# Expert stage of a graph and mixture-of-experts kernel: the second layer's low half moved from GpSimd to VectorE, GpSimd left with the gathers

## The chip, the cores and the metric
One Trainium2 chip, one core. The metric is the time of the whole kernel on the device in microseconds, the median of several runs. All times below are microseconds unless marked ns.

## The reference
A graph part comes first: 3125 nodes with 256 features, layer-normalised, three rounds of a sparse product over 50000 edges with a normalisation each, and the mean added to the input. A mixture of experts follows, and that is the part that the change touches:

```python
gate_logits = x @ gate_w + gate_b
topk_vals, topk_idx = jax.lax.top_k(gate_logits, K)
topk_w = jax.nn.softmax(topk_vals, axis=-1)
h = jax.nn.relu(jnp.einsum('bsh,ehf->bsef', x, w1) + b1)
expert_out = jnp.einsum('bsef,efh->bseh', h, w2) + b2
sel = jnp.take_along_axis(expert_out, topk_idx[:, :, :, None], axis=2)
moe = jnp.sum(topk_w[..., None] * sel, axis=2)
```

There are 16 experts, each token goes to K = 2 of them, the hidden width is F = 512 and the feature width D = 256. The result is normalised once more and added to x.

## The kernel before, in words
The kernel runs phases one after the other, each a block with its own program for each engine: tables, the building of a matrix, three rounds of products (`phase_rounds`), routing (`phase_route`), experts (`phase_experts`), and the combination (`phase_combine`). All engines meet between blocks.

Routing sorts the 6250 (token, expert) pairs by expert into 40 tiles of 256 rows (MT = 40, TB = 256). It leaves the token number of each row (`routes.token`, 128 x 80), the expert of each tile (`routes.expert`) and the first layer's bias of each tile (`routes.b1`).

In `phase_experts` the weights of all experts are loaded once into SBUF by SyncE (L1297). Each float32 operand of a product is split in two parts of the type fp32r, a high part (rounded) and a low part (the rest), and a product is three matmuls: high x high, high x low, low x high. Each tile t goes through these steps, with two buffers (u = t % 2) of every tile:

- GpSimd, `collect` (L1313 and on): waits until the transposes of tile t - 2 are done, copies the tile's two columns of token numbers (L1320), does a one-column add on itself (L1323), which the gathers stand behind, and issues two gathers of 128 rows (L1325).
- TensorE, `turn`: four transposes of the gathered rows into PSUM (L1473).
- ScalarE and VectorE split: `w_high` (L1363) and `x_high` (L1369) on ScalarE, `w_low` (L1422) and `x_low` (L1427) on VectorE. The weights of the tile's expert are split anew for each tile, one 128 x 1024 operation per layer.
- TensorE, `first`: 24 matmuls into `ps_h` (L1488).
- ScalarE, `hidden`: bias and relu into `hid`, four operations (L1380).
- VectorE: the rounding `hid_high` (L1435). GpSimd, `low`: the rest `hid_low` (L1335).
- TensorE, `second`: 24 matmuls into `ps_o` (L1505).
- VectorE, `result`: the bias of the second layer is added into `y_t`, two operations (L1443). ScalarE issues the store of the tile (L1385) and the load of that bias (L1392).

The order of the work is written out by hand, and each engine executes its own in that order. In `run(t)` TensorE turns tile t + 1, does the first layer of t and the second layer of t - 1. ScalarE splits the second layer's weights of t and the first layer's of t + 1, rounds the tokens of t + 1, does the hidden tile of t, stores t - 2 and loads the bias of t. VectorE does the low parts of the same weights and tokens, the rounding of the hidden tile of t, and the result of t - 1. GpSimd gathers three tiles ahead of the low half that it does next. Every use of an expert's weights or bias on ScalarE and VectorE begins with `expert_of`, a load of the expert's number into a register (L1287): two a tile on VectorE, three on ScalarE.

`phase_combine` gathers the two results of each token with 50 indirect DMAs of GpSimd (L1595) while VectorE mixes and normalises groups of rows (L1654 and on).

Of the kernel before, what the change touches and what calls it, by code (L numbers as in the profile page):

```python
# [18 lines left out]
F32 = mybir.dt.float32  # L19
# [3 lines left out]
U32 = mybir.dt.uint32  # L23
# [4 lines left out]
P = 128  # L28
# [1170 lines left out]
def phase_experts(nc, s, routes, w1, w2, b2, y_dram, ys_dram):  # L1199


    with ExitStack() as ctx:
# [13 lines left out]
        x_t = sb("x_t", [P, 2, HALVES, D])  # L1216
        token_t = sb("token_t", [P, 2, HALVES], U32)
        go_tile = sb("go_tile_e", [P, 1])
        x_high = sb("x_high", [P, 2, KD, TB], F32R)
# [18 lines left out]

        token_ready = sem("token_ready")
        go = sem("collect_may_start")  # L1240
        w_high_ready = [sem(f"w{n}_high_ready") for n in (1, 2)]
# [43 lines left out]

        def expert_of(eng, t):
            return eng.value_load(routes.expert[0:1, one(t)], min_val=0, max_val=s.E - 1)  # L1287

# [17 lines left out]
        @block.gpsimd  # L1306
        def _(pool):
            g = nc.gpsimd
            g.memset(ones[:], 1.0).then_inc(tabs, 1)
            pool.wait_ge(tabs, 1)  # L1310
            g.affine_select(out=ident[:], in_=ones[:], pattern=[[1, P]], compare_op=ALU.is_equal,
                            fill=0.0, base=0, channel_multiplier=-1).then_inc(tabs, 1)

            def collect(t, u):


                if late(t, 2):
                    pool.wait_ge(x_turned, t - 1)
                two = slice(t * HALVES, (t + 1) * HALVES) if isinstance(t, int) else bass.DynSlice(t * HALVES, HALVES)
                g.tensor_copy(token_t[:, u, :], routes.token[:, two]).then_inc(token_ready, 1)  # L1320
                pool.wait_ge(token_ready, t + 1)
                pool.wait_ge(go, t + 1)
                g.tensor_tensor(go_tile[:], go_tile[:], go_tile[:], ALU.add).then_inc(go, 1)  # L1323
                for h in range(HALVES):
                    g.indirect_dma_start(  # L1325
                        out=x_t[:, u, h, :], out_offset=None, in_=y_dram,
                        in_offset=bass.IndirectOffsetOnAxis(ap=token_t[:, u, h:h + 1], axis=0),
                    ).then_inc(x_loaded[u], 16)

            def low(t, u):  # L1330

                pool.wait_ge(hid_high_ready, t + 1)
                if late(t, 2):
                    pool.wait_ge(second_done, t - 1)
                g.tensor_tensor(hid_low[:, u, :, :], hid[:, u, :, :], hid_high[:, u, :, :].bitcast(F32),  # L1335
                                ALU.subtract).then_inc(hid_low_ready, 1)

            g.memset(go_tile[:], 0.0).then_inc(go, 1)
            collect(0, 0)
            collect(1, 1)  # L1340
            collect(2, 0)
            for t in range(2):
                collect(t + 3, 1 - t)
                low(t, t)
            with pool.Fori(1, MT // 2 - 2) as j:
                collect(j * 2 + 3, 1)
                low(j * 2, 0)
                collect(j * 2 + 4, 0)
                low(j * 2 + 1, 1)
            collect(MT - 1, 1)  # L1350
            for t in range(MT - 4, MT):
                low(t, t % 2)

        @block.scalar
        def _(act):
            a = nc.scalar

            def weights(n, t, u):
                e = expert_of(act, t)
                act.wait_ge(w_loaded, e * 32 + 32)  # L1360
                if late(t, 2):
                    act.wait_ge((first_done, second_done)[n], t - 1)
                a.activation(w_high[n][:, u, :], of_expert(w_raw[n], e), ACT.Copy).then_inc(w_high_ready[n], 1)  # L1363
# [23 lines left out]

            def load_b2(t, u):
                e = expert_of(act, t)
                if late(t, 2):  # L1390
                    act.wait_ge(y_ready, (t - 1) * HALVES)
                act.dma_start(b2_t[:, u, :], b2[bass.DynSlice(e, 1), :].broadcast_to([P, D])).then_inc(b2_loaded[u], 16)  # L1392

            def run(t, u):
                if there(t):
                    weights(1, t, u)
                if there(t + 1):
                    weights(0, t + 1, 1 - u)
                    tokens(t + 1, 1 - u)
# [4 lines left out]
                if there(t):  # L1404
                    load_b2(t, u)

            weights(0, 0, 0)
            tokens(0, 0)
# [7 lines left out]
        def _(dve):  # L1416
            v = nc.vector

            def weights(n, t, u):
                e = expert_of(dve, t)  # L1420
                dve.wait_ge(w_high_ready[n], t + 1)
# [8 lines left out]
            def hidden(t, u):  # L1430
                dve.wait_ge(hid_ready, (t + 1) * KF)
                if late(t, 2):
                    dve.wait_ge(second_done, t - 1)
                    dve.wait_ge(hid_low_ready, t - 1)
                v.tensor_copy(hid_high[:, u, :, :], hid[:, u, :, :]).then_inc(hid_high_ready, 1)  # L1435

            def result(t, u):
# [7 lines left out]
            def run(t, u):  # L1445
                if there(t):
                    weights(1, t, u)
                if there(t + 1):
                    weights(0, t + 1, 1 - u)
                    tokens(t + 1, 1 - u)  # L1450
# [4 lines left out]

            weights(0, 0, 0)
            tokens(0, 0)
# [278 lines left out]
```

## Time and profile before

| | before |
|---|---|
| median of 3 runs | 1659.64 (1659.26 to 1660.94) |
| the profiled execution | 1658.17 |
| its span | 1656.4 |
| TensorE busy | 1271.4 (77%) |
| VectorE busy | 1214.1 (73%) |
| ScalarE busy | 731.2 (44%) |
| GpSimd busy | 370.8 (22%) |

The span is the time from the first to the last instruction of one profiled execution; the time of the same execution has 1.77 around it. A busy share is an average over all phases. The experts' stage lasts from about 1256.5 to 1563.8, and nearly all of GpSimd's busy time lies there and behind it. A matmul's end is modelled, and matmuls overlap, so the distance between two starts tells more than a duration.

### The profile page before, as it was taken

What the parts mean: (1) busy time and instruction counts of PE and PEld (TensorE: products, weight loads), DVE (VectorE), ACT (ScalarE), POOL (GpSimd) and SP (SyncE); (2) the same over time, 40 slices, a digit from 0 to 9 for tenths busy, and PEclk for the clock granted to TensorE, in tenths of its full rate; (3) what the DMA queues carried; (4) which work ended last, traced back from release to release, by engine and by line L of the source; (5) the groups of instructions that cost most, each with busy time, mean ns of one, the idle gap of its engine ahead of it and who ended that gap; (6) DMA issues with size and microseconds to landing.
All of it is one profiled execution on the core that took longest, in us unless ns stands there. A gap on an engine that the chain in (4) does not pass through costs nothing. (4 is left out here: it accounts for less than half of the span.)

```text
span 1656.4 us, 30925 instructions
## 1 busy us (share of the span) xinstructions
PE 1271.4 (77%) x9151; PEld 1132.9 (68%) x9153; DVE 1214.1 (73%) x2034; ACT 731.2 (44%) x1401; POOL 370.8 (22%) x324
## 2 busy tenths in 40 slices
PE   4466776767739999999999999999346888888500
PEld 1466666666628888888888888888345888888500
DVE  8899999999828556756656565655763999999466
ACT  2233333333325455645556555444323555556211
POOL 2200000000000000000000000000704999999474
PEclk9789888888869999999999999999556999999855
DMA  2166766666676666656666566564124873333463
GB/s 92 52 174 175 181 179 174 178 173 180 175 238 187 197 185 185 186 168 191 184 185 185 168 178 191 178 197 128 62 98 140 265 220 89 92 91 92 118 214 111
DMA packets 229026, 267.32 MB, mean 161 GB/s; under 512 B 16061, under 2 KB 172356, under 8 KB 228960
## 3 DMA queue, kind: packets, MB, share of 16 engines
q1 hardware_dynamic: 205696, 234.01, 49.6%
q0 software_dynamic: 6624, 16.90, 3.7%
q10 hardware_dynamic: 16640, 15.73, 3.1%
q14 instruction: 50, 0.41, 0.1%
q8 instruction: 16, 0.26, 0.1%
HBM read 175.51 MB, written 91.07 MB: 161 GB/s over the span
## 5 line engine op out<-in xcount | busy, mean ns | idle before, releaser
L830 PE MATMUL ps_rows<-h_both,a_high 128*128 (+1 forms) x1875 | 507.2, 398 | 36.6 <-DVE a_low L710 31.3
L710 DVE TENSOR_TENSOR a_low<-a_raw,a_high 128x640 fp32r<-128x640 f32 x375 | 305.9, 824 | 235.7 <-ACT a_high L640 232.7
L640 ACT ACTIVATE a_high<-a_raw 128x640 fp32r<-128x640 f32 x375 | 274.9, 742 | 293.5 <-PE ps_rows L833 278.5
L830 PEld LDWEIGHTS ps_rows<-h_both,a_high 128*128 128x128 f32 x1875 | 331.2, 191 | 94.5 <-issue 31.7
L523 PE MATMUL ps_w<-lo_hot,key_w 128*128 128x160 bf16 x2736 | 259.9, 264 | 56.8 <-DVE key_w L459 56.6
L833 PEld LDWEIGHTS ps_rows<-h_both,a_low 128*128 128x128 f32 x1875 | 276.1, 191 | 32.9
L523 PEld LDWEIGHTS ps_w<-lo_hot,key_w 128*128 128x128 bf16 x2736 | 244.4, 112 | 63.1 <-issue 62.3
L833 PE MATMUL ps_rows<-h_both,a_low 128*128 (+1 forms) x1875 | 284.8, 283 | 0.0
L432 ACT ACTIVATE win<-ps_w 128x480 f32<-128x480 f32 x304 | 148.9, 576 | 261.9 <-PE ps_w L523 139.4
L1422 DVE TENSOR_TENSOR w_low<-w_raw,w_high 128x1024 fp32r<-128x1024 f32 x80 | 186.8, 2372 | 30.7 <-ACT w_high L1363 30.7
L459 DVE TENSOR_TENSOR key_w<-key_hot,tab_marks 128x1536 bf16<-128x1536 bf16 x228 | 208.9, 951 | 0.0
L976 POOL MEMSET all_ones<- 128x800 f32 x1 | 0.8, 765 | 696.4 <-POOLq L537 696.4
L1363 ACT ACTIVATE w_high<-w_raw 128x1024 fp32r x80 | 80.5, 1053 | 99.3 <-PE ps_o L1505 85.2
L1505 PE MATMUL ps_o<-w_high,hid_high 128*128 128x256 f32 x320 | 94.3, 295 | 36.3 <-POOL hid_low L1335 36.3
L1335 POOL TENSOR_TENSOR hid_low<-hid,hid_high 128x1024 fp32r<-128x1024 f32 x40 | 95.7, 2393 | 14.0 <-DVE hid_high L1435 13.2
L627 POOL MEMSET x<- 128x256 f32 x1 | 0.3, 312 | 421.4 <-POOLq L338 421.4
L1488 PE MATMUL ps_h<-x_high,w_high 128*128 128x256 f32 x320 | 93.1, 291 | 0.0
L451 DVE TENSOR_TENSOR key_hot<-key_tab,tab_marks 128x1536 bf16<-128x1536 bf16 x76 | 72.8, 958 | 24.9 <-issue 17.8
L1505 PEld LDWEIGHTS ps_o<-w_high,hid_high 128*128 128x128 f32 x320 | 60.9, 190 | 43.8 <-issue 37.6
L1505 PE MATMUL ps_o<-w_high,hid_low 128*128 128x256 f32 x320 | 90.4, 282 | 0.0
L1505 PE MATMUL ps_o<-w_low,hid_high 128*128 128x256 f32 x320 | 90.4, 282 | 0.0
L1488 PE MATMUL ps_h<-x_low,w_high 128*128 128x256 f32 x320 | 89.6, 280 | 0.0
(226 smaller groups left out, 1635.9 us busy)
## 6 DMA issues: line engine op xcount, KB each, us to landing
a_raw<-a SPq DMA_DIRECT2D x375, 320.0 KB, 3.1
a<-win SPq DMA_DIRECT2D x380, 180.0 KB
w_raw<-in_L_ffn_w SPq DMA_DIRECT2D x32, 512.0 KB, 5.0
results_sorted<-y_t ACTq DMA_DIRECT2D x40, 256.0 KB, 2.1
b_t<-in_L_ffn_b ACTq DMA_DIRECT2D x40, 128.0 KB, 3.1
hf<-in_x SPq DMA_DIRECT2D x1, 3072.0 KB
x<-in_x SPq DMA_DIRECT2D x1, 3072.0 KB
tokens<-hf SPq DMA_DIRECT2D x4, 768.0 KB
```

Of the source, the lines that this page charges most:

```text
L432: ins = nc.scalar.activation(win[:, i, bank * WIDE:(bank + 1) * WIDE], ps_w[:, i % 2, bank * 512:bank * 512 + WIDE], ACT.Copy)
L459: v.tensor_tensor(key_w[:, u, k, :, :, :], key_hot[:, u, :, :, :], mark(b, 2 + k, P), ALU.mult).then_inc(hot_ready, 1)
L523: ins = mm(ps_w[:, u, bass.DynSlice(places[j], LO)], key_w[:, u, k, j // 2, :, j % 2], lo_hot[:, u, j // 2, :, j % 2], start=False, stop=F ...
L640: a.activation(a_high[:, u, :], a_raw[:, u, :], ACT.Copy).then_inc(high_split, 1)
L710: v.tensor_tensor(a_low[:, u, :], a_raw[:, u, :], a_high[:, u, :].bitcast(F32), ALU.subtract).then_inc(low_split, 1)
L830: nc.tensor.matmul(ps[:, banks[w][r], :], a_high[:, u, r * P:(r + 1) * P], both, start=first, stop=False, skip_group_check=True)
L833: ins = nc.tensor.matmul(ps[:, banks[w][r], 0:D], a_low[:, u, r * P:(r + 1) * P], upper, start=False, stop=last, skip_group_check=True)
L1335: g.tensor_tensor(hid_low[:, u, :, :], hid[:, u, :, :], hid_high[:, u, :, :].bitcast(F32), ALU.subtract).then_inc(hid_low_ready, 1)
L1363: a.activation(w_high[n][:, u, :], of_expert(w_raw[n], e), ACT.Copy).then_inc(w_high_ready[n], 1)
L1422: v.tensor_tensor(w_low[n][:, u, :], of_expert(w_raw[n], e), w_high[n][:, u, :].bitcast(F32), ALU.subtract).then_inc(w_low_ready[n], 1)
L1488: ins = mm(ps_h[:, u, f, :], w[0][:, u, at], x[:, u, k, :], start=(n == 0), stop=(n == 3 * KD - 1))
L1505: ins = mm(ps_o[:, u, half, :], h[:, u, f, tokens], w[1][:, u, at], start=(n == 0), stop=(n == 3 * KF - 1))
```

## The change
GpSimd's two tiles and the semaphores around the copy and the add go away. Its program becomes a plain row of 80 gathers, whose token numbers are read from `routes.token` itself. The subtraction `hid_low` is issued by VectorE right behind the rounding `hid_high`, for which it waits. One load brings the numbers of the experts of t and t + 1 into registers, on ScalarE and on VectorE, and `weights` and `load_b2` get them as an argument. The core of the diff:

```diff
-        token_t = sb("token_t", [P, 2, HALVES], U32)
-        go_tile = sb("go_tile_e", [P, 1])
...
-        token_ready = sem("token_ready")
-        go = sem("collect_may_start")
...
-        def expert_of(eng, t):
-            return eng.value_load(routes.expert[0:1, one(t)], min_val=0, max_val=s.E - 1)
+        def experts_of(engine, t, n):
+
+            at = slice(t, t + n) if isinstance(t, int) else bass.DynSlice(t, n)
+            _, values = nc.values_load_multi_w_load_instructions(
+                routes.expert[0:1, at], engines=[engine], min_val=0, max_val=s.E - 1)
+            return values
...
-            def collect(t, u):
-
-
-                if late(t, 2):
+            for t in range(MT):
+                if t >= 2:
                     pool.wait_ge(x_turned, t - 1)
-                two = slice(t * HALVES, (t + 1) * HALVES) if isinstance(t, int) else bass.DynSlice(t * HALVES, HALVES)
-                g.tensor_copy(token_t[:, u, :], routes.token[:, two]).then_inc(token_ready, 1)
-                pool.wait_ge(token_ready, t + 1)
-                pool.wait_ge(go, t + 1)
-                g.tensor_tensor(go_tile[:], go_tile[:], go_tile[:], ALU.add).then_inc(go, 1)
                 for h in range(HALVES):
                     g.indirect_dma_start(
-                        out=x_t[:, u, h, :], out_offset=None, in_=y_dram,
-                        in_offset=bass.IndirectOffsetOnAxis(ap=token_t[:, u, h:h + 1], axis=0),
-                    ).then_inc(x_loaded[u], 16)
-
-            def low(t, u):
-
-                pool.wait_ge(hid_high_ready, t + 1)
-                if late(t, 2):
-                    pool.wait_ge(second_done, t - 1)
-                g.tensor_tensor(hid_low[:, u, :, :], hid[:, u, :, :], hid_high[:, u, :, :].bitcast(F32),
-                                ALU.subtract).then_inc(hid_low_ready, 1)
...
+                        out=x_t[:, t % 2, h, :], out_offset=None, in_=y_dram,
+                        in_offset=bass.IndirectOffsetOnAxis(
+                            ap=routes.token[:, t * HALVES + h:t * HALVES + h + 1], axis=0),
+                    ).then_inc(x_loaded[t % 2], 16)
...
             def run(t, u):
                 if there(t):
-                    weights(1, t, u)
+                    now = experts_of(mybir.EngineType.Activation, t, 2 if there(t + 1) else 1)
+                    weights(1, t, u, now[0])
                 if there(t + 1):
-                    weights(0, t + 1, 1 - u)
+                    weights(0, t + 1, 1 - u, now[1])
                     tokens(t + 1, 1 - u)
...
                 v.tensor_copy(hid_high[:, u, :, :], hid[:, u, :, :]).then_inc(hid_high_ready, 1)
+                dve.wait_ge(hid_high_ready, t + 1)
+                v.tensor_tensor(hid_low[:, u, :, :], hid[:, u, :, :], hid_high[:, u, :, :].bitcast(F32),
+                                ALU.subtract).then_inc(hid_low_ready, 1)
```

VectorE's `run` changes in the same way as ScalarE's.

## Rows read from the trace of the kernel before

**Rows 1.** Windows: the last round and the experts' stage; busy time per engine, clock, DMA.

```profile
core 0: us, PE busy (x) PEld busy (x) DVE busy (x) ACT busy (x) POOL busy (x), PEclk, DMA share, GB/s
1130.00:1160.00 30.00, 30.00 (x174) 26.29 (x172) 14.50 (x24) 9.64 (x13) 0.00 (x0) 1.00 0.36 108
1280.00:1550.00 270.00, 237.38 (x1959) 230.28 (x1958) 249.65 (x228) 155.02 (x298) 243.17 (x181) 1.00 0.46 136
```

**Rows 2.** Timeline of GpSimd, one tile: start, duration, engine, line, operation, idle time before.

```profile
1400.86 1.19 POOL L1320 COPY token_t<-r_token 128x2 uint32 x1
1402.13 1.07 POOL L1323 TENSOR_TENSOR go_tile_e<-go_tile_e 128x1 f32<-128x1 f32 x1
1403.34 1.13 POOL L1325 DMA_INDIRECT x_t<-tokens,token_t  x1
1404.78 0.95 POOL L1325 DMA_INDIRECT x_t<-tokens,token_t  x1 [0.31 <-PE ps_x L1473]
1405.75 2.39 POOL L1335 TENSOR_TENSOR hid_low<-hid,hid_high 128x1024 fp32r<-128x1024 f32 x1
```

**Rows 3.** Timeline of VectorE, the same tile.

```profile
1398.34 4.80 DVE L1422 TENSOR_TENSOR w_low<-w_raw,w_high 128x1024 fp32r<-128x1024 f32 x2 [0.55 <-ACT w_high L1363]
1403.06 0.68 DVE L1427 TENSOR_TENSOR x_low<-ps_x,x_high 128x512 fp32r<-128x512 f32 x1
1403.66 0.68 DVE L1435 CAST hid_high<-hid 128x1024 fp32r<-128x1024 f32 x1
1404.26 0.74 DVE L1443 TENSOR_TENSOR y_t<-ps_o,b_t 128x256 f32<-128x256 f32 x2
1405.55 3.69 DVE L1422 TENSOR_TENSOR w_low<-w_raw,w_high 128x1024 fp32r<-128x1024 f32 x1 [0.54 <-ACT w_high L1363]
```

**Rows 4.** Timeline of TensorE, the same tile: first matmuls of both layers, last of the first.

```profile
1401.05 0.38 PE L1505 MATMUL ps_o<-w_high,hid_high 128*128 128x256 f32 x1 [0.98 <-POOL hid_low L1335]
...
1404.35 0.36 PE L1488 MATMUL ps_h<-x_high,w_high 128*128 128x256 f32 x1
...
1407.14 0.28 PE L1488 MATMUL ps_h<-x_high,w_low 128*128 128x256 f32 x1
```

**Rows 5.** Timeline of ScalarE, the same tile: weight copies and the hidden tile.

```profile
1404.34 2.01 ACT L1363 ACTIVATE w_high<-w_raw 128x1024 fp32r x2 [2.60 <-PE ps_o L1505]
...
1407.89 1.20 ACT L1380 ACTIVATE hid<-ps_h,b_t 128x256 f32<-128x256 f32 x3
```

**Rows 6.** Line L1422 (duration ns min/median/max), and two subtractions beside a gather (timeline).

```profile
L1422 DVE TENSOR_TENSOR w_low<-w_raw,w_high x80: 1209/1224/3830, 1263.4 to 1548.7; 128x1024 fp32r<-128x1024 f32 x80
...
1265.92 2.36 DVE L1422 TENSOR_TENSOR w_low<-w_raw,w_high 128x1024 fp32r<-128x1024 f32 x2 [0.62 <-ACT w_high L1363]
1266.36 1.61 POOL L1325 DMA_INDIRECT x_t<-tokens,token_t  x1 [0.30 <-issue]
```

**Rows 7.** Line L1287: the loads of expert numbers in VectorE's queue.

```profile
L1287 DVEq TENSOR_LOAD <-r_expert x80: 298/306/325, 1256.5 to 1547.5; - x80
```

**Rows 8.** Timeline of the stage's start: first copy, first gather, first second layer.

```profile
1257.07 0.18 POOL L1320 COPY token_t<-r_token 128x2 uint32<-128x2 uint32 x1
...
1258.05 1.21 POOL L1325 DMA_INDIRECT x_t<-tokens,token_t  x1 [0.53 <-issue]
...
1278.20 0.38 PE L1505 MATMUL ps_o<-w_high,hid_high 128*128 128x256 f32 x1 [1.73 <-POOL hid_low L1335]
```

**Rows 9.** Line L1325, the gathers: time from issue to landing.

```profile
DMA to landing us min/median/max: 2.7/3.6/6.0
```

**Rows 10.** Timeline of the stage's end: the last two second layers, the last rounding.

```profile
1550.04 0.39 PE L1505 MATMUL ps_o<-w_high,hid_high 128*128 128x256 f32 x1
...
1551.87 0.69 DVE L1435 CAST hid_high<-hid 128x1024 fp32r<-128x1024 f32 x1 [0.80 <-ACT hid L1380]
...
1555.05 0.40 PE L1505 MATMUL ps_o<-w_high,hid_high 128*128 128x256 f32 x1 [1.92 <-POOL hid_low L1335]
```

**Rows 11.** Timeline of the last phase: two-input operations of VectorE beside a gather.

```profile
1625.00 5.63 DVE L1654 SCALAR_TENSOR_TENSOR y_again<-found,r_weight,y_again 128x256 f32<-128x256 f32 x14 [7.43 <-DMA found<-results_sorted,r_place]
...
1627.40 4.05 POOL L1595 DMA_INDIRECT found<-results_sorted,r_place  x1 [0.30 <-issue]
```

More of the change, by code:

```diff
@@ L1312, in _ @@
                             fill=0.0, base=0, channel_multiplier=-1).then_inc(tabs, 1)
-            def collect(t, u):
-                if late(t, 2):
+            for t in range(MT):
+                if t >= 2:
                     pool.wait_ge(x_turned, t - 1)
-                two = slice(t * HALVES, (t + 1) * HALVES) if isinstance(t, int) else bass.DynSlice(t * HALVES, HALVES)
-                g.tensor_copy(token_t[:, u, :], routes.token[:, two]).then_inc(token_ready, 1)
-                pool.wait_ge(token_ready, t + 1)
-                pool.wait_ge(go, t + 1)
-                g.tensor_tensor(go_tile[:], go_tile[:], go_tile[:], ALU.add).then_inc(go, 1)
                 for h in range(HALVES):
                     g.indirect_dma_start(
-                        out=x_t[:, u, h, :], out_offset=None, in_=y_dram,
-                        in_offset=bass.IndirectOffsetOnAxis(ap=token_t[:, u, h:h + 1], axis=0),
-                    ).then_inc(x_loaded[u], 16)
-            def low(t, u):
-                pool.wait_ge(hid_high_ready, t + 1)
-                if late(t, 2):
-                    pool.wait_ge(second_done, t - 1)
-                g.tensor_tensor(hid_low[:, u, :, :], hid[:, u, :, :], hid_high[:, u, :, :].bitcast(F32),
-                                ALU.subtract).then_inc(hid_low_ready, 1)
[L1338 to L1352, printed above, removed]
+                        out=x_t[:, t % 2, h, :], out_offset=None, in_=y_dram,
+                        in_offset=bass.IndirectOffsetOnAxis(
+                            ap=routes.token[:, t * HALVES + h:t * HALVES + h + 1], axis=0),
+                    ).then_inc(x_loaded[t % 2], 16)
         @block.scalar
@@ L1356, in _, with weights @@
             a = nc.scalar
-            def weights(n, t, u):
-                e = expert_of(act, t)
+            def weights(n, t, u, e):
                 act.wait_ge(w_loaded, e * 32 + 32)
@@ L1386, in store, with load_b2 @@
                               y_t[:, u, :, :]).then_inc(y_stored[u], 16)
-            def load_b2(t, u):
-                e = expert_of(act, t)
+            def load_b2(t, u, e):
                 if late(t, 2):
@@ L1404, in run @@
                 if there(t):
-                    load_b2(t, u)
-            weights(0, 0, 0)
+                    load_b2(t, u, now[0])
+            weights(0, 0, 0, experts_of(mybir.EngineType.Activation, 0, 1)[0])
             tokens(0, 0)
@@ L1417, in _, with weights @@
             v = nc.vector
-            def weights(n, t, u):
-                e = expert_of(dve, t)
+            def weights(n, t, u, e):
                 dve.wait_ge(w_high_ready[n], t + 1)
@@ L1446, in run @@
                 if there(t):
-                    weights(1, t, u)
+                    now = experts_of(mybir.EngineType.DVE, t, 2 if there(t + 1) else 1)
+                    weights(1, t, u, now[0])
                 if there(t + 1):
-                    weights(0, t + 1, 1 - u)
+                    weights(0, t + 1, 1 - u, now[1])
                     tokens(t + 1, 1 - u)
@@ L1454, in run @@
                     result(t - 1, 1 - u)
-            weights(0, 0, 0)
+            weights(0, 0, 0, experts_of(mybir.EngineType.DVE, 0, 1)[0])
             tokens(0, 0)
```

## The prediction
> **What bounds the kernel now.** I cut the span into stages and read the experts' stage, the only one the diff touches, by windows. From 1280 to 1550 us three engines are nearly full at once: TensorE is busy 237.4 of 270 us, VectorE 249.7, GpSimd 243.2, at a granted clock of 1.00, that is 2.4 GHz [rows 1]. Shares this close don't say who leads, so I took one tile from the timeline of each engine and looked for the one with no wait in it.
>
> GpSimd has almost none [rows 2]. One round is the copy of the token numbers (1.19), a one-column add (1.07), two gathers (1.13 and 0.95) and the low half of the hidden tile (2.39): 6.73 us, and the gaps bring it to the period. VectorE repeats at 1398.34 and 1405.55, so a tile takes 7.21 us, and it idles 0.54 of them behind ScalarE [rows 3]. TensorE waits 0.98 for GpSimd's low half before each second layer [rows 4]. So GpSimd leads, TensorE follows, and ScalarE's weight copy follows TensorE's second layer [rows 5].
>
> The second thing to see is that VectorE and GpSimd hold each other up. A weight subtraction that starts 0.20 ahead of GpSimd's low half takes 3.69 [rows 2, 3]; two in a row take 2.36 together when GpSimd only runs a gather, and 1.22 is the median of one [rows 6]. The excess, some 2.47, is GpSimd's 2.39 and a little. The other way round, the copy takes 1.19 here and 0.18 where VectorE is idle [rows 2, 8]. The Trainium skill (SBUF — State Buffer, Who interferes with whom) describes an exclusive lock between these two engines, held for a whole instruction; the trace agrees, with 3.69 against 1.22.
>
> **The change, part by part.** *GpSimd* loses the copy, the add and the low half: 4.65 of 6.73 per tile. Its two gathers stay, 2.1 us and gaps of 0.3. They are also issued earlier: today the queue holds them behind the low half and both small operations, some 4.7 us.
>
> *VectorE* gains the low half. Its price is not in the trace on this engine. Lower end: 1.22, for the weight subtraction has the same operation, shape and types. Upper end: 2.4, what GpSimd takes. I take 1.22, the row that is this engine's own. It also waits for its own rounding just ahead (0.68); I put 0.1 on that wait, an estimate: without one the next operation starts 0.08 before the last ends (1403.06 + 0.68 against 1403.66), and that much and a little is lost. Behind it in VectorE's queue stand the result of the tile before, the two weight subtractions and the token subtraction. With the lock gone a tile costs VectorE 0.68 + 0.1 + 1.22 + 0.74 + 2.36 + 0.68 = 5.8 us [rows 3, 6], instead of 7.21 x 249.7 / 270 = 6.67 [rows 1].
>
> *The loads of expert numbers.* VectorE's queue has 80 of them, 0.31 each [rows 7]; two a tile become one that brings two numbers, ScalarE's three become one. The load stands ahead of the weight subtraction, and today VectorE idles there for ScalarE anyway [rows 3], so I cost the saving at nothing. If that cover is gone, a load costs at most 0.5 with its register work, against a slack of 6.2 - 5.8 = 0.4 on VectorE; two numbers in one load I bound by one and by two loads of today.
>
> *TensorE* then has no wait for GpSimd. Its own work sets the period: a second layer starts at 1401.05, then four transposes, the first layer from 1404.35, whose last matmul starts at 1407.14 [rows 4]. One more matmul step, (1407.14 - 1404.35) / 23 = 0.12, and a start-up of 0.02: 6.23 us. Three lines of this cycle need checking. The low half: the first layer ends about 1407.42, ScalarE's hidden tile 1409.09 [rows 5], rounding and low half add 2.0, so 1411.1, and TensorE's next second layer but one wants it at 1407.26 + 6.23 = 1413.5: 2.4 to spare. The weights: ScalarE starts its copies at 1404.34, released by a second layer, and the subtractions follow 1.2 later [rows 3, 5]; with VectorE free about then, both are done a good 2 us ahead of use. The gathers: two buffers, so one may go once the transposes of two tiles earlier are done, and is wanted two periods, 12.4 us, later; 2.5 us on GpSimd and a landing of at most 6.0 [rows 9] fit. What is late next is therefore TensorE itself. That it runs without a pause at full clock is seen in the earlier stage: 30.0 of 30 us at 1.00 [rows 1].
>
> *The sum.* The first second layer starts at 1278.20 [rows 8], that of tile 38 at 1550.04 [rows 10]: 38 intervals, 7.15 on average. At 6.23 they take 236.7 instead of 271.8: **35.1 us off**. At the start TensorE waits 1.73 for the first low half [rows 8]; it gets 1.16 shorter on VectorE, and the first gather no longer stands behind a copy and an add, which now put it 0.98 after the copy's start, of which 0.53 is idle and may stay. I take 0.45 for each of the first two tiles: **2.0 off** in all (bounds 0.5 and 2.5). At the end the last second layer comes 5.01 after that of tile 38; by the rows the rounding begins 1.83 after it, takes 0.69, and 1.22 with two short steps follow: 3.82, **1.2 off**. Nothing else moves: the copy and add are gone with their semaphores, the freed tiles hold nothing, and the queues of SyncE and ScalarE carry the same DMAs. 38.3 in all. The profiled execution took 1658.17 (span 1656.4 and 1.77 around it); so 1619.9. The median of the runs is 1.47 above it: **1621 us**.
>
> **The rivals.** *VectorE leads (1628 to 1647).* If the low half costs more than 1.22, or a load or the wait for its own rounding shows, VectorE's 5.8 passes 6.23. At the upper end of 2.4 it is 7.0, less what overlaps; I take periods of 6.4 to 6.9, which by 38 x (7.15 - period) + 3.2 save 32 to 13 us. For it: the slack is only 0.4. Against: all its terms are rows of this engine in this stage, and three of them ran with a gather beside them.
>
> *The gathers starve, faster still (1643).* In the last stage one gather takes 4.05 us, because VectorE runs 14 two-input operations back to back and it comes through only when they end (1625.00 + 5.63 = 1630.63; the gather ends 1631.45) [rows 11]. After the change VectorE has such operations for 3 x 1.22 + 0.68 = 4.3 us of a tile. If no gather could proceed under any of them, a tile would need 4.3 + 2 x 1.25 = 6.8 on GpSimd: 13.3 + 3.2 = 16.5 us saved. The Trainium skill bears on this from both sides (SBUF — State Buffer, SBUF: two separate sides, and Who interferes with whom): a gather from GpSimd's queue is starved while VectorE copies in its fast mode, but two-input subtractions leave it alone. By the second half the gathers would cost nothing here and the time would stay 1621; the row of 4.05 speaks against that half, the row of 1.13 beside VectorE's rounding against the first.
>
> *The gathers starve, slower (about 1685).* The same place with a higher price: each of the two gathers is held as long as the worst one, 4.05, or nearly. At 3.3 each with a gap of 0.3, GpSimd needs 7.2 a tile and the gain is gone; that is the point from which it decides. At 4.05 it needs 8.7; half way, 7.9, the 38 intervals cost 28.5 more, less 3.2 at the ends: 1685. Against it: the gather beside two weight subtractions took 1.61 and came through between them [rows 6], and the token subtraction and the results read PSUM and leave openings of 1.4 us a tile.
>
> *It does nothing (1657 to 1662).* The weight subtraction's 3.69 could have another cause than GpSimd, in part; if 1.4 of the 2.47 stayed, VectorE would again need 5.8 + 1.4 = 7.2. The pair in 2.36 [rows 6] speaks against it.
>
> **How the numbers follow.** TensorE leads: 0.64. VectorE leads: 0.19. Gathers starve, still faster: 0.07. Gathers starve, slower: 0.06. Nothing: 0.04. A measurement of this kernel tells 0.2%, 3.3 us, from no change. Faster 0.64 + 0.19 + 0.07 = 0.90, same 0.04, slower 0.06. The likeliest case itself goes from a period of 6.05, without any start-up ahead of the two layers, and the best ends (41.8 + 2.5 + 1.2 off: 1614) to one of 6.4 (1628). The range runs from there to the starved but faster case, 1643, and takes in most of the case in which VectorE leads; what is left out is the slower one, nothing, and the ends of two others, some 0.15.
>
> **What would show it.** Right: in 1300 to 1500 a tile every 6.2 us, TensorE without a wait ahead of the second layer; weight subtractions all at 1.2 and the low half at 1.2 on VectorE; VectorE busy 5.6 to 5.9 of a period and idle behind ScalarE; gathers of 1 to 2.5 us and long idle times on GpSimd; the stage some 38 us shorter, all others unchanged. Wrong: TensorE waiting for the tokens (starvation), or for the low halves with VectorE full (VectorE leads); a low half near 2.4; weight subtractions still at 3.7.

## The result

Over eight runs each the median is 1616.89 us after the change (1614.89 to 1623.57) against 1659.01 before (1655.11 to 1665.91): a ratio of 0.9749, 95% interval 0.9729 to 0.9769, which takes 41.6 us off. The prediction was 1621, 38 off.

The two profiled executions took 1658.17 and 1614.21, 43.96 apart. I cut them where SyncE issues the first weight load and where it issues the first load of the last phase; that is the experts' stage. It took 1563.16 - 1256.49 = 306.67 before and, by the rows below, 264.55 after: 42.12 less. The phases ahead of it, whose code is the same, were 2.45 shorter in this execution, the last phase 0.67 longer; neither belongs to the change.

The windows of the kernel after, as in [rows 1]: a stretch in the middle of the stage.

```profile
core 0: us, PE busy (x) PEld busy (x) DVE busy (x) ACT busy (x) POOL busy (x), PEclk, DMA share, GB/s
1280.00:1510.00 230.00, 230.00 (x1948) 230.00 (x1947) 204.96 (x262) 154.75 (x301) 78.58 (x70) 1.00 0.53 159
```

TensorE has no gap left in 230 us. GpSimd fell from 90% busy to 34%, VectorE from 92% to 89%, with the low half added.

The timeline of GpSimd after, over one tile and a little, to be held against [rows 2]:

```profile
1401.59 0.95 POOL L1318 DMA_INDIRECT x_t<-tokens,r_token  x1 [3.26 <-PE ps_x L1445]
1402.85 0.95 POOL L1318 DMA_INDIRECT x_t<-tokens,r_token  x1 [0.30 <-issue]
1407.74 1.10 POOL L1318 DMA_INDIRECT x_t<-tokens,r_token  x1 [3.94 <-PE ps_x L1445]
1409.14 1.49 POOL L1318 DMA_INDIRECT x_t<-tokens,r_token  x1 [0.30 <-issue]
```

Two gathers, then 3 to 4 us of waiting for the transposes that free the buffer. The gather of 1.49 starts while VectorE is in its weight subtractions (1408.60 to 1410.95 in this trace); the one of 1402.85 starts 0.12 ahead of such a pair and takes 0.95, as it does alone. The timeline of VectorE after, against [rows 3]:

```profile
1399.75 0.69 DVE L1403 CAST hid_high<-hid 128x1024 fp32r<-128x1024 f32 x1 [0.50 <-ACT hid L1349]
1400.48 1.23 DVE L1405 TENSOR_TENSOR hid_low<-hid,hid_high 128x1024 fp32r<-128x1024 f32 x1
1401.62 0.75 DVE L1414 TENSOR_TENSOR y_t<-ps_o,b_t 128x256 f32<-128x256 f32 x2
1402.97 2.36 DVE L1390 TENSOR_TENSOR w_low<-w_raw,w_high 128x1024 fp32r<-128x1024 f32 x2 [0.60 <-issue]
1405.24 0.69 DVE L1395 TENSOR_TENSOR x_low<-ps_x,x_high 128x512 fp32r<-128x512 f32 x1
1406.06 0.69 DVE L1403 CAST hid_high<-hid 128x1024 fp32r<-128x1024 f32 x1
```

The low half costs VectorE 1.23, and starts 0.04 after its rounding ends. The pair of weight subtractions is down from 4.80 to 2.36, and over the whole stage no subtraction is held up (line view, min/median/max in ns, as in [rows 6]; then the loads of expert numbers on VectorE's and ScalarE's queues, as in [rows 7]):

```profile
L1390 DVE TENSOR_TENSOR w_low<-w_raw,w_high x80: 1214/1219/1227, 1260.8 to 1506.8; 128x1024 fp32r<-128x1024 f32 x80
...
L1285 ACTq TENSOR_LOAD <-r_expert x41: 485/759/1436, 1254.0 to 1503.7; - x41
L1285 DVEq TENSOR_LOAD <-r_expert x41: 317/526/549, 1254.1 to 1505.5; - x41
```

And the timeline of the stage's corners: of the kernel before, what [rows 8, 10] leave out (the first weight load, the first matmul of tile 0's first layer, the last matmul of the last second layer, the first load of the last phase); then of the kernel after, TensorE's first and last second layers between the corners, as in [rows 4, 8, 10]:

```profile
1256.49 95.10 SPq L1297 DMA_DIRECT2D w_raw<-in_L_ffn_w  x32
...
1268.81 0.56 PE L1488 MATMUL ps_h<-x_high,w_high 128*128 128x256 f32 x1
...
1559.39 0.28 PE L1505 MATMUL ps_o<-w_high,hid_low 128*128 128x256 f32 x1
...
1563.16 0.36 SPq L1576 DMA_DIRECT2D gm<-in_L_ffn_gamma  x1
```

```profile
1254.04 6.61 SPq L1297 DMA_DIRECT2D w_raw<-in_L_ffn_w  x4
...
1265.83 0.56 PE L1460 MATMUL ps_h<-x_high,w_high 128*128 128x256 f32 x1
...
1274.85 0.39 PE L1477 MATMUL ps_o<-w_high,hid_high 128*128 128x256 f32 x1 [0.41 <-DVE hid_low L1405]
...
1401.07 0.36 PE L1460 MATMUL ps_h<-x_high,w_high 128*128 128x256 f32 x1
...
1407.22 0.36 PE L1460 MATMUL ps_h<-x_high,w_high 128*128 128x256 f32 x1
...
1508.08 0.28 PE L1477 MATMUL ps_o<-w_high,hid_high 128*128 128x256 f32 x1
...
1511.95 0.39 PE L1477 MATMUL ps_o<-w_high,hid_high 128*128 128x256 f32 x1 [0.88 <-DVE hid_low L1405]
...
1514.77 0.28 PE L1477 MATMUL ps_o<-w_high,hid_low 128*128 128x256 f32 x1
...
1518.59 0.36 SPq L1548 DMA_DIRECT2D gm<-in_L_ffn_gamma  x1
```

A tile takes 1407.22 - 1401.07 = 6.15. The 42.12 us split by these rows, beside what the prediction gave to each part:

| part of the stage | before | after | gain | predicted |
|---|---|---|---|---|
| start to the first second layer | 21.71 | 20.81 | 0.9 | 2.0 |
| 38 intervals between second layers | 271.84 | 233.23 | 38.6 | 35.1 |
| from that of tile 38 to the last | 5.01 | 3.87 | 1.1 | 1.2 |
| the last one, first to last matmul | 4.34 | 2.82 | 1.5 | 0 |

### The profile page after: what moved, and what is told of

The parts are those of the page before. It is cut to its first block and busy times, and to the rows that moved or that the text cites. A ratio compares the mean times of both kernels' runs of the same rounds, so it can differ in the third digit from the quotient of the medians.

```text
span 1612.5 us, 30448 instructions
## 1 busy us (share of the span) xinstructions
PE 1260.0 (78%) x9151; PEld 1129.9 (70%) x9153; DVE 1172.2 (73%) x2074; ACT 731.2 (45%) x1401; POOL 201.0 (12%) x203
## 5 line engine op out<-in xcount | busy, mean ns | idle before, releaser
L523 PEld LDWEIGHTS ps_w<-lo_hot,key_w 128*128 128x128 bf16 x2736 | 240.8, 111 | 80.9 <-issue 79.8
L1390 DVE TENSOR_TENSOR w_low<-w_raw,w_high 128x1024 fp32r<-128x1024 f32 x80 | 94.3, 1220 | 20.9 <-ACT w_high L1332 12.2
L1318 POOL DMA_INDIRECT x_t<-tokens,r_token x80 | 90.2, 1127 | 145.0 <-PE ps_x L1445 132.3
L1460 PE MATMUL ps_h<-x_high,w_low 128*128 128x256 f32 x320 | 91.4, 286 | 0.0
L1477 PE MATMUL ps_o<-w_high,hid_high 128*128 128x256 f32 x320 | 90.0, 281 | 1.3 <-DVE hid_low L1405 1.3
L453 DVE TENSOR_TENSOR lo_hot<-lo_tab,tab_marks 128x1920 bf16<-128x1920 bf16 x76 | 87.6, 1152 | 0.0
```

Source lines behind the costliest of these rows:

```text
L453: v.tensor_tensor(lo_hot[:, u, :, :, :], tab.lo_tab[:].unsqueeze(1).broadcast_to([P, PAIRS, LO, 2]), mark(b, 1, LO), ALU.is_equal).then_in ...
L523: ins = mm(ps_w[:, u, bass.DynSlice(places[j], LO)], key_w[:, u, k, j // 2, :, j % 2], lo_hot[:, u, j // 2, :, j % 2], start=False, stop=F ...
L1318: g.indirect_dma_start(out=x_t[:, t % 2, h, :], out_offset=None, in_=y_dram, in_offset=bass.IndirectOffsetOnAxis(ap=routes.token[:, t * HA ...
L1390: v.tensor_tensor(w_low[n][:, u, :], of_expert(w_raw[n], e), w_high[n][:, u, :].bitcast(F32), ALU.subtract).then_inc(w_low_ready[n], 1)
L1460: ins = mm(ps_h[:, u, f, :], w[0][:, u, at], x[:, u, k, :], start=(n == 0), stop=(n == 3 * KD - 1))
L1477: ins = mm(ps_o[:, u, half, :], h[:, u, f, tokens], w[1][:, u, at], start=(n == 0), stop=(n == 3 * KF - 1))
```

## The experiments

The theory: GpSimd's round of 7.2 us set the pace, VectorE stood close behind with 2.4 us a tile lost to the lock, TensorE leads afterwards. Beside each median stands the experts' stage of the profiled execution, cut as above, since the phases around it move by some us from run to run. The kernel before, run beside them, had medians of 1656 to 1658.

### One part of the change at a time

**The low half alone.** GpSimd keeps its copies and adds:

```diff
             def collect(t, u):
...
-            def low(t, u):
...
                 v.tensor_copy(hid_high[:, u, :, :], hid[:, u, :, :]).then_inc(hid_high_ready, 1)
+                dve.wait_ge(hid_high_ready, t + 1)
+                v.tensor_tensor(hid_low[:, u, :, :], hid[:, u, :, :], hid_high[:, u, :, :].bitcast(F32),
+                                ALU.subtract).then_inc(hid_low_ready, 1)
```

> The kernel before with one part of the change: the low half of the hidden tile goes to VectorE, GpSimd keeps its copies, its adds and its gathers, and the loads of expert numbers stay three and two a tile. Theory (GpSimd's chain of 7.2 us a tile led, then TensorE at 6.15): GpSimd is left with 1.19 + 1.07 + 1.13 + 0.95 and gaps, some 4.8 a tile, so TensorE leads here too, at 6.15 a tile: 38 to 42 us under the kernel before. Rival (the copies and adds are what cost, since they lock VectorE or are locked out by it): a period of 6.6 or more, a gain of 20 us or less.

Measured: 1611.8 us, ratio to before 0.9718 (0.9689 to 0.9748); stage 262.3. The whole gain, from this part. With the low half gone from GpSimd the copy takes 0.25 in the median (0.99 at most) and the add 0.19 (they were 1.19 and 1.07 in [rows 2]): they had been waiting, not working. The stage is even 2.3 shorter than with the whole change, 2.0 of it in the 38 intervals (231.2 against 233.2), with TensorE busy without a gap in both; why its matmuls follow each other a little faster here stays open, and the intervals of the two ratios overlap.

**The copies and adds alone.** The gathers read the token numbers in place, the low half stays on GpSimd, whose program is written out tile by tile instead of as a loop (a run below shows that this alone changes nothing):

```diff
-                g.tensor_copy(token_t[:, u, :], routes.token[:, two]).then_inc(token_ready, 1)
-                pool.wait_ge(token_ready, t + 1)
-                pool.wait_ge(go, t + 1)
-                g.tensor_tensor(go_tile[:], go_tile[:], go_tile[:], ALU.add).then_inc(go, 1)
...
+            for t in range(MT):
+                if t + 3 < MT:
+                    collect(t + 3, (t + 3) % 2)
+                low(t, t % 2)
```

> The kernel before with the other part: copies and adds gone, gathers in a plain row, the low half stays on GpSimd. GpSimd then needs 2.39 + 1.13 + 0.95 and gaps, some 5.1 a tile. Theory (GpSimd's chain led, and behind it stands VectorE, which its low half locks out for 2.4 a tile): the period falls from 7.15 to VectorE's 6.7 or so, half way to TensorE's 6.15: 13 to 24 us under the kernel before, weight subtractions still at 3.6 for one of two. Rival A (only the length of GpSimd's chain counts, the lock costs nothing): 6.15 a tile, 38 us under it. Rival B (VectorE with its lock led all along): 7.1 a tile, within 4 us of it.

Measured: 1617.1 us, ratio 0.9751 (0.9732 to 0.977); stage 265.8. The whole gain again. My half-way value fell, rival A's number holds. GpSimd's and VectorE's timelines of this kernel say why the lock costs so little here:

```profile
1398.86 2.40 POOL L1325 TENSOR_TENSOR hid_low<-hid,hid_high 128x1024 fp32r<-128x1024 f32 x1 [0.64 <-DVE hid_high L1416]
1401.41 1.76 POOL L1314 DMA_INDIRECT x_t<-tokens,r_token  x1 [0.15 <-issue]
1403.48 0.94 POOL L1314 DMA_INDIRECT x_t<-tokens,r_token  x1 [0.31 <-issue]
```

```profile
1399.15 0.76 DVE L1424 TENSOR_TENSOR y_t<-ps_o,b_t 128x256 f32<-128x256 f32 x2 [0.38 <-PE ps_o L1486]
1400.45 3.02 DVE L1403 TENSOR_TENSOR w_low<-w_raw,w_high 128x1024 fp32r<-128x1024 f32 x2 [0.54 <-ACT w_high L1344]
1403.40 0.68 DVE L1408 TENSOR_TENSOR x_low<-ps_x,x_high 128x512 fp32r<-128x512 f32 x1
```

GpSimd now has 0.64 of idle time in a round, so it starts its low half as soon as the rounding is done, 1.6 us ahead of the weight subtractions and beside the result, which reads PSUM and isn't held up (0.76 for its two operations, 0.74 in [rows 3]). The pair takes 3.02, not 4.80. What the lock costs isn't a fixed price: it depends on what the other engine has in hand while the low half runs.

**The loads alone.**

```diff
-                    weights(1, t, u)
+                    now = experts_of(mybir.EngineType.DVE, t, 2 if there(t + 1) else 1)
+                    weights(1, t, u, now[0])
```

> The kernel before with the loads alone: two numbers in one load, one load a tile on ScalarE and on VectorE. Theory (the loads lie beside waits for TensorE): within 4 us of the kernel before. Rival (the queue work of 0.45 to 0.5 per load is on the path): 0.5 to 1 us a tile, 18 to 38 us under it.

Measured: 1656.6 us, ratio 0.9997 (0.9986 to 1.0007); stage 307.0. Nothing, as costed.

So the parts don't add up: each of two gives all, the third nothing. Either cut takes GpSimd's round under what TensorE needs, and there the period stays: 6.14 with the whole change, 6.09 with the low half alone, 6.14 with the copies alone (38 intervals each).

### Why the round was 7.2

**A setting instead of the add.** GpSimd's program is written out tile by tile in both of these kernels; in the first the add becomes an operation that reads no SBUF:

```diff
-                g.tensor_tensor(go_tile[:], go_tile[:], go_tile[:], ALU.add).then_inc(go, 1)
+                g.memset(go_tile[:], 0.0).then_inc(go, 1)
```

> The kernel before, GpSimd's program written out tile by tile instead of as a loop, and its one-column add made a setting of the same column to zero, which writes SBUF and reads none; copy, gathers, low half and all waits stay. Theory (the chain of 7.2 a tile is not work but waits for the lock: the add has 0.19 of work and waits 0.9 for VectorE's second weight subtraction): the wait goes, the chain falls to 6.2 or less, TensorE leads: 30 to 42 us under the kernel before. Rival (the wait moves on to the copy or the gather behind it): within 8 us of the kernel before.

> The kernel before with GpSimd's program written out tile by tile and nothing else changed: the control of the run with the setting. Theory: within 4 us of the kernel before, the same 7.2 a tile. Rival (the loop's own instructions on GpSimd, its branches and register sums, hold the chain): 6.9 or less a tile, 10 us or more under it.

Measured: the control 1657.7 us, ratio 1.0004 (0.9988 to 1.002), stage 306.4: the loop's own instructions cost nothing. The kernel with the setting 1642.0, ratio 0.9916 (0.9898 to 0.9934), stage 291.8: 15 us off, between the theory and the rival. Its GpSimd and its VectorE:

```profile
1407.13 2.41 POOL L1335 TENSOR_TENSOR hid_low<-hid,hid_high 128x1024 fp32r<-128x1024 f32 x1
1409.48 1.19 POOL L1320 COPY token_t<-r_token 128x2 uint32<-128x2 uint32 x1
1410.74 0.10 POOL L1323 MEMSET go_tile_e<- 128x1 f32 x1
1410.98 1.66 POOL L1325 DMA_INDIRECT x_t<-tokens,token_t  x1
```

```profile
1407.40 4.37 DVE L1414 TENSOR_TENSOR w_low<-w_raw,w_high 128x1024 fp32r<-128x1024 f32 x2 [0.43 <-ACT w_high L1355]
```

The setting takes 0.10 while VectorE subtracts, so it doesn't wait. But the wait didn't go: the gather behind it now takes 1.66 instead of 1.13, and ends 0.87 after the pair of subtractions (1407.40 + 4.37 = 1411.77). Half of the add's time was saved, half moved one place down.

With this the rows of before read differently [rows 2, 3]. The low half takes 2.34 to 2.43 in all 40 tiles of the kernel before, of this one and of that with the copies gone, so it isn't what waits, though the profile shows a subtraction starting 0.20 ahead of it; the subtraction is stretched until some 1.1 us after the low half ends. The pair of subtractions from 1398.34 to 1403.14 holds the low half within it, and the add ends at 1403.20, 0.06 after the pair. The two engines took turns: low half, first subtraction, then the copy that had waited for it; second subtraction, then the add that had waited for that. A round is the sum of these turns, 2.4 + 1.2 + 1.2, and of two gathers with their gaps, 2.4: 7.2. GpSimd had only some 5 us of work of its own in it, VectorE 4.5. I don't show more than that the pattern stands in the trace, goes with either part, and shrinks when the add's wait is cut.

### What leads after the change

**Fewer matmuls.** A part of the computation is left out: the low weights times the high tokens of the first layer.

```diff
-                        for w, x in ((w_high, x_high), (w_high, x_low), (w_low, x_high)):
+                        for w, x in ((w_high, x_high), (w_high, x_low)):
```

> The kernel after, with 8 of the first layer's 24 matmuls left out (low weights times high tokens), so that TensorE has 0.94 us less to do in a tile. Theory (TensorE leads after the change, VectorE stands close behind it): the period falls from 6.15 to VectorE's 5.5 to 5.8, 13 to 25 us under the kernel after. Rival (something else holds 6.15, ScalarE or the gathers): within 4 us of the kernel after.

Measured: 1593.8 us, 23 under the kernel after; stage 244.6. In the window from 1290 to 1470 VectorE issues 222 operations, seven a tile, so a tile takes 180 x 7 / 222 = 5.68:

```profile
1290.00:1470.00 180.00, 171.79 (x1386) 164.58 (x1387) 171.52 (x222) 131.78 (x254) 70.87 (x64) 1.00 0.62 181
```

VectorE is busy 95% of it and TensorE has gaps again. So TensorE led after the change, and VectorE stands 0.47 us a tile behind it.

**The low half twice on VectorE.**

```diff
                 v.tensor_tensor(hid_low[:, u, :, :], hid[:, u, :, :], hid_high[:, u, :, :].bitcast(F32),
+                                ALU.subtract).then_inc(once, 1)
+                dve.wait_ge(once, t + 1)
+                v.tensor_tensor(hid_low[:, u, :, :], hid[:, u, :, :], hid_high[:, u, :, :].bitcast(F32),
                                 ALU.subtract).then_inc(hid_low_ready, 1)
```

> The kernel after, with the low half computed twice in a row on VectorE, so that VectorE has 1.25 us more to do in a tile. Theory (VectorE has some 0.65 to spare beside TensorE's 6.15): VectorE leads at 6.6 to 6.8 a tile, 17 to 25 us over the kernel after. Rival (VectorE's spare time is larger than it looks, since it also waits for others): within 5 us of it. Rival (VectorE already shares the lead): 48 us over it, 1.25 for each of 38 tiles.

Measured: 1643.8 us, 27 over the kernel after; stage 292.9, 28.3 longer. The 38 intervals have 258.8 of it, 25.6 more than after, or 0.67 for each: a period of 6.81, so of 1.25 us added some 0.58 were hidden, not far from 0.65. The other 2.7, which took the time 2 us past the upper end, lie at the stage's end: the last second layer comes 1.1 later after that of tile 38, and it takes 4.35 instead of 2.82, at a granted clock of 0.61 (1542.60 to 1547.00). VectorE is busy 97% from 1290 to 1490, so it leads here. TensorE's last second layer, and VectorE's timeline of one tile:

```profile
1542.59 0.39 PE L1481 MATMUL ps_o<-w_high,hid_high 128*128 128x256 f32 x1 [1.89 <-DVE hid_low L1409]
```

```profile
1407.58 0.75 DVE L1418 TENSOR_TENSOR y_t<-ps_o,b_t 128x256 f32<-128x256 f32 x2
1408.63 2.36 DVE L1391 TENSOR_TENSOR w_low<-w_raw,w_high 128x1024 fp32r<-128x1024 f32 x2 [0.30 <-issue]
```

The 0.30 ahead of the subtraction is time for which the trace names no other engine; it stands where the queue has the load of the expert numbers. In the kernel after the gap is there too, 0.60, and costs nothing beside TensorE.

**Two more gathers a tile**, into a spare buffer:

```diff
+                for h in range(HALVES):
+                    if t >= 1:
+                        pool.wait_ge(spare_in[h], 16 * t)
+                    g.indirect_dma_start(
+                        out=spare[:, h, :], out_offset=None, in_=y_dram,
+                        in_offset=bass.IndirectOffsetOnAxis(
+                            ap=routes.token[:, t * HALVES + h:t * HALVES + h + 1], axis=0),
+                    ).then_inc(spare_in[h], 16)
```

> The kernel after, with two more gathers of 128 rows a tile on GpSimd into a spare buffer that nobody reads, behind the two that are used. Four gathers need 4 x 1.25 = 5.0 of a period of 6.15, and what VectorE's operations hold them up. Theory (the gathers have room, and are held up for 0.5 us each now and then): within 8 us of the kernel after. Rival (gathers starve behind VectorE's two-input operations): GpSimd leads at 6.8 or more a tile, 25 us or more over it.

Measured: 1624.4 us, 7.5 over the kernel after, just inside the theory's bound; stage 272.7, 8.1 longer. Of these, 5.7 are lost ahead of the first second layer, the other 2.4 in the 38 intervals. At the start the extra gathers stand ahead of the third tile's, which are issued 12.1 after the first weight load, not 7.6, while the weights are still being loaded, and the first layer behind that wait runs at a granted clock of 0.50 (1280.85 to 1286.12):

```profile
1280.08 1.12 PE L1457 MATMUL ps_x<-ident_e,x_t 128*128 128x128 f32 x4 [3.06 <-DMA x_t<-tokens,r_token]
```

From 1290 to 1490 TensorE is busy 198.1 of 200 us, and GpSimd 141.7. The gathers did not starve with twice their number.

### The lock by itself

**GpSimd with a subtraction more**, of constants, its result unused, and **GpSimd with a setting more**, of the same 128 x 768, each behind the tile's gathers of the kernel after:

```diff
+                g.tensor_tensor(spare[:], ones[:].unsqueeze(1).broadcast_to([P, 6, P]),
+                                ones[:].unsqueeze(1).broadcast_to([P, 6, P]), ALU.subtract).then_inc(spare_done, 1)
```

```diff
+                g.memset(spare[:], 0.0).then_inc(spare_done, 1)
```

> The kernel after, with one operation more on GpSimd in each tile, behind its gathers: a subtraction of 128 x 768 that reads constants in SBUF and whose result nobody uses, some 1.8 us by the rate of the low half. GpSimd stays far from full. Theory (it locks VectorE's two-input operations out for its whole length, and VectorE has 0.65 to spare): 6.5 to 7.3 a tile, 13 to 44 us over the kernel after. Rival (the two engines settle in phases in which the lock falls beside operations that don't need it, as in the run in which only the copies went): within 5 us of it.

> The kernel after, with one operation more on GpSimd in each tile, behind its gathers: the setting of 128 x 768 columns to zero, which writes SBUF and reads none. Theory (only an operation that reads SBUF meets VectorE's two-input subtractions): within 4 us of the kernel after, weight subtractions all at 1.2. Rival (any operation of GpSimd locks VectorE out): some of them longer by the length of the setting.

Measured: with the subtraction 1645.1 us, ratio to before 0.994 (0.9924 to 0.9956), stage 295.9, 31 longer than after, though GpSimd is busy 58% only: within the theory's bounds, and here the two engines did not settle in phases that hide the lock. With the setting 1613.9, ratio 0.9751, stage 264.0: nothing. The timeline of both engines of the first, then the line view of VectorE's weight subtractions in the second (busy us, mean ns):

```profile
1403.49 1.48 POOL L1327 TENSOR_TENSOR spare<-ones_e 128x768 f32<-128x768 f32 x1
...
1403.23 3.96 DVE L1395 TENSOR_TENSOR w_low<-w_raw,w_high 128x1024 fp32r<-128x1024 f32 x2
```

```profile
L1395 DVE TENSOR_TENSOR w_low<-w_raw,w_high 128x1024 fp32r<-128x1024 f32 x80 | 94.5, 1222 | 22.1 <-ACT w_high L1337 14.2
```

The pair is 3.96 - 2.36 = 1.6 longer, GpSimd's 1.48 and a little; the setting of 0.76, which in 38 of 40 tiles lies beside a subtraction for 0.3 us or more, leaves the weight subtractions at 1.21 to 1.30. The Trainium skill (SBUF — State Buffer, Who interferes with whom) says that a VectorE operation with two SBUF inputs meets only an operation of GpSimd that reads SBUF, not one that only writes; these two runs agree, with 1.6 against 0.

### The two ends of the stage

**Work for TensorE while it waits for the first tokens**, and **a longer wait ahead of the last second layer**:

```diff
             pe.wait_ge(tabs, 2)
+            for _ in range(16):
+                nc.tensor.transpose(ps_o[:, 1, 0, 0:P], ident[:, :], ident[:, :])
             turn(0, 0)
+            for _ in range(20):
+                nc.tensor.transpose(ps_o[:, 1, 0, 0:P], ident[:, :], ident[:, :])
```

```diff
+                if isinstance(t, int) and t == MT - 1:
+                    v.tensor_tensor(hid_low[:, u, :, :], hid[:, u, :, :], hid_high[:, u, :, :].bitcast(F32),
+                                    ALU.subtract).then_inc(once, 1)
+                    dve.wait_ge(once, 1)
```

> The kernel after, with 36 transposes of the identity on TensorE that nobody reads, 16 ahead of the first tile's transposes and 20 ahead of the second's, while TensorE waits for the first gathers anyway. Theory (the start gave 0.9 us and not the predicted 2.0, because the first layer of tile 0 runs at the lower clock for nearly its whole length, 5.0 us against 4.2 in the kernel before): with work ahead of it the clock is up when it begins, that layer takes 2.9 to 3.5 us, and the stage is 1 to 2.5 us shorter than the kernel after. Rival (it is held by operands that come late): the layer's start or its matmuls stay where they are, within 0.5 us.

> The kernel after, with the low half computed twice for the last tile only, so that TensorE waits some 2.1 us instead of 0.9 ahead of the last second layer; in the kernel before it waited 1.9 there. Theory (the last second layer took 4.3 us in the kernel before and 2.8 after because the clock fell in the longer wait): it is at the lower clock again, and the layer takes 4 to 4.7 us. Rival (the clock has nothing to do with that wait): 2.8 us.

Measured, the first: 1612.0 us, ratio to before 0.9729 (0.9712 to 0.9747). Its stage is 261.5, 3.1 shorter than after, a little more than expected: 2.2 in the first layer of tile 0 and 0.9 ahead of it, where the second tile's transposes began 0.5 sooner and took 0.4 less; the intervals of the two ratios overlap, so the time alone doesn't tell it from the kernel after. In its timeline the first layer of tile 0 takes 2.95 us up to the next transposes, at a granted clock of 1.00 (1267.20 to 1270.10), where the kernel after takes 5.15 (1265.83 to 1270.98) at a granted clock of 0.51 from 1265.80 to 1270.90, the lower of the two levels, 1.2 GHz, almost throughout:

```profile
1267.20 0.36 PE L1460 MATMUL ps_h<-x_high,w_high 128*128 128x256 f32 x1
...
1270.15 0.60 PE L1445 MATMUL ps_x<-ident_e,x_t 128*128 128x128 f32 x4
...
1274.02 0.39 PE L1477 MATMUL ps_o<-w_high,hid_high 128*128 128x256 f32 x1 [0.40 <-DVE hid_low L1405]
```

But the start also differs from execution to execution. In the run with the longer wait at the end, whose start is the code of the kernel after unchanged, the same layer took 3.83 at a granted clock of 0.73 (the windows view below, its last three columns clock, DMA share and GB/s), and the first second layer came 19.05 after the first weight load, not 20.81:

```profile
1267.60:1271.40 3.80, 3.80 (x26) 3.80 (x25) 1.52 (x2) 0.69 (x2) 1.92 (x2) 0.73 0.48 155
```

So the clock sets what that layer costs, and of the 2.2 us some belong to the execution; at 2.95 it is still 0.9 under the shorter of the two.

That run, the second, took 1614.4 in its one timed execution: the theory fell. TensorE waited 2.14 and still ran the last second layer at a granted clock of 1.00:

```profile
1513.59 0.39 PE L1482 MATMUL ps_o<-w_high,hid_high 128*128 128x256 f32 x1 [2.14 <-DVE hid_low L1410]
```

## Why the prediction was right, and where it was off

**GpSimd leads, TensorE takes over: right.** TensorE is without a gap after the change, taking matmuls from it shortens the stage, and the three kernels that cut GpSimd's round under what TensorE needs stop at 6.09 to 6.14. In the sum, 38.3 against 42.1 in the stage, two terms were 3.5 and 1.5 too small and one was 1.1 too large; that they partly cancel is luck.

**The period, 6.23: mis-sized by 0.09.** It measured 233.23 / 38 = 6.14, 3.5 us in all. I took the distance from a second layer's first matmul over the four transposes to the end of a first layer, at a place where that second layer had waited, and its first two matmuls stand further apart after a wait than in the middle of a run. That start-up goes with the wait.

**VectorE: the price of the low half right, the slack too.** 1.22 was taken, 1.23 measured; the wait for its own rounding 0.04, not 0.1. Predicted slack 0.4; the runs with more VectorE work and with less TensorE work give 0.58 and 0.47. The rival that VectorE leads was the nearest one, as its share said.

**The lock as a price of 2.4 a tile on VectorE: wrong in kind.** It made no difference to the sum, since the low half left GpSimd altogether, but I would have predicted 13 to 24 us for the copies alone, and they give 41. The lock's cost follows from the order in which the two engines meet: on the pair of subtractions 2.4 in [rows 3] and 0.7 in the run with the copies gone, with the same low half and the same subtractions.

**The loads cost nothing: right**, though a load of two numbers takes 0.53 on VectorE's queue and 0.76 on ScalarE's, where a load of one took 0.31 and 0.28.

**The gathers starve: no.** A gather beside weight subtractions takes up to 1.92 in the kernel after, and twice as many of them cost 8.1 us, most of it at the start. The worst row of before, 4.05 in the last phase, is still there in the profile after, beside the same 14 operations. The Trainium skill (SBUF — State Buffer, Who interferes with whom) infers that two-input operations such as these subtractions leave GpSimd free to write the descriptors, the list of transfers, of a DMA; that holds here for the time of the kernel, not for every gather, as the one shown above, which starts within them, takes 1.49 against 0.95.

**The start, 2.0: the step that failed, at 0.9.** The low half did come 1.3 earlier for TensorE (a wait of 0.41 instead of 1.73). The second tile's transposes came 0.5 earlier in the stage, where I had counted 0.45 for each of the first two tiles. And the first layer of tile 0, which now begins 0.5 sooner, ran 0.8 longer at the lower clock (5.15 against 4.34, granted clock 0.51 against 0.63). I had left the clock out. With work ahead of that layer it takes 2.95. But 0.9 is the figure of one pair of executions: by the start of the run with the longer last wait, which is the same code, the gain is 21.71 - 19.05 = 2.7. The predicted 2.0 lies between the two, so the miss is within what two executions of the same start differ by.

**The end: 1.5 us that I had not costed.** The last second layer ran at a granted clock of 0.64 before (1555.0 to 1559.7) and of 1.00 after. That a shorter wait alone is the reason is refuted by the run with the longer wait. What differs is what came ahead of it: before, TensorE had waited about 1 us in every tile, after, not at all. The other traces go with that: with waits in every tile and some 1.9 ahead of the last layer the clock fell in all five kernels that have both (before, the loads alone, written out, the setting, the low half twice), to 0.61 to 0.67 over the layer's matmul starts; with an unbroken run and a wait of 2.04 (the copies alone) or 2.14 it stayed at 1.00. That this is the cause, and not the moment at which the wait falls, is still a guess and stays open.

## What to carry to other kernels

When two engines that share a lock are both nearly full, don't add up their busy times and don't price the lock by one tile: look which operation of the one ends when which of the other begins, since most of a busy small operation may be a wait. Then ask which engine needs the most work of its own, here TensorE with 6.15 of 7.2; either of two cuts that broke the pattern got there, and both together got nothing more, while the setting in place of the add, which only shortened it, got 15 of 41 us. Move one part at a time: here the smallest edit, dropping two operations that had 0.4 us of work, was worth as much as moving 2.4.

## What the runs showed of the hardware

Operations of GpSimd on a column or two, 0.18 to 0.19 alone, stood in the profile with 1.07 to 1.19 each, all of the difference a wait behind VectorE's subtraction. A setting of the same column took 0.10 at the same place. TensorE's clock at either end of the stage was worth as much as the change's own gain there: the same first layer took 5.15, 3.83 and 2.95 us at granted clocks of 0.51, 0.73 and 1.00, the same second layer 4.34 and 2.82. Waits of 2.04 and 2.14 after a long unbroken run did not lower it, where one of 1.92 after tiles with waits went with a fall.
